# Statistics two steps ahead, weight halves first in their step, down maxima before the down splits

### Which function is being tuned?

```python
x = x + xattn(layernorm(x), ctx_4096)      # fake-quantised q1 @ q2, 2 x 1024 x 2048 rows
x = x + ffn(layernorm(x))

def ffn(x):                                # I = 1024, H = 2048
    x = x.reshape(-1, H).astype(bfloat16)
    qg, sg = dynamic_quant(x, inv_gate)    # xs = x * inv; scale = max|xs| / 127; q = round(xs / scale)
    qu, su = dynamic_quant(x, inv_up)
    gate = (qg @ w_gate.T) * sg * s_wgate
    up = (qu @ w_up.T) * su * s_wup
    inter = clip(silu(gate) * up, -10, 10).astype(bfloat16)
    qi, si = dynamic_quant(inter, inv_inter)
    return (qi @ w_down.T) * si * s_wdown
```

### What was edited?

The statistics of a tile go out four steps ahead in the step count instead of three (tile n+4 in step n), with tile 3 done ahead of `quantise(2)` in step 0; ScalarE's high halves move from the end of their step to near its start; the up splits move from steps 6 to 13 to steps 7 to 14; the second half of the down maxima moves from step 24 to step 21, and the down splits run without a gap in steps 22 to 29. The load of a tile keeps its place and its condition.

```diff
         def x2_ahead(n):
-            return n + 3 if n + 3 < NT else None
+            return n + 4 if n + 4 < NT else None
 
         abs_at = {1: ((2, 0), (2, 1)), 2: ((2, 2), (2, 3)), 4: ((3, 0), (3, 1)), 5: ((3, 2), (3, 3)),
-                  19: ((4, 0), (4, 1), (5, 0), (5, 1)), 24: ((6, 0), (6, 1), (7, 0), (7, 1))}
-        scale_at = {6: 2, 20: 3, 25: 4}
-        split_at = {6 + g: (2, g) for g in range(4)}
-        split_at.update({10 + g: (3, g) for g in range(4)})
-        split_at.update({20 + g: (4 + g // 2, g % 2) for g in range(4)})
-        split_at.update({25 + g: (6 + g // 2, g % 2) for g in range(4)})
+                  19: ((4, 0), (4, 1), (5, 0), (5, 1)), 21: ((6, 0), (6, 1), (7, 0), (7, 1))}
+        scale_at = {6: 2, 20: 3, 22: 4}
+        split_at = {7 + g: (2, g) for g in range(4)}
+        split_at.update({11 + g: (3, g) for g in range(4)})
+        split_at.update({22 + g: (4 + g // 2, g % 2) for g in range(8)})
 ...
@@ def w_abs(p, g):
-                elif n == 20:
-                    act.wait_ge(lo_done, 40)
 ...
@@ def w_hi(p, g):
+                elif n == 32:
+                    act.wait_ge(abs_done, 24)
 ...
@@ ScalarE
             h_bf16(2)
+            silu(0, 0)
+            h_bf16(3)
             for n in range(JOBS):
                 t = n - NT
                 if 1 <= n <= NT:
                     silu(n - 1, 1)
-                if n == 0:
-                    silu(0, 0)
+                if n in split_at:
+                    w_hi(*split_at[n])
                 if t >= 1:
                     cast_qi(t - 1)
 ...
                 for p, g in abs_at.get(n, ()):
                     w_abs(p, g)
-                if n in split_at:
-                    w_hi(*split_at[n])
 ...
@@ VectorE
                 if n == 0:
                     evac(0, 0)
+                    ln2_stats(3)
                 if n + 2 < JOBS:
                     quantise(n + 2)
```

More of the change, by code:

```diff
@@ L87, in build @@
         junk_late = at("abs_junk_late", 176, [P, 4 * CW], u8)
-        junk_down = [at("abs_junk_down0", unit_kb(16), [P, 4 * CW], u8), at("abs_junk_down1", unit_kb(3), [P, 4 * CW], u8)]
+        junk_down = at("abs_junk_down", unit_kb(16), [P, 4 * CW], u8)
         swd_b = at("down_scales_b", c0, [P, NCH, CW], fp32)
@@ L514, in w_abs @@
                     act.wait_ge(lo_done, 32)
-                elif n == 20:
-                    act.wait_ge(lo_done, 40)
                 if n:
                     act.wait_ge(abs_done, n)
-                junk = junk_early if n < 8 else junk_late if n < 16 else junk_down[n // 20]
+                junk = junk_early if n < 8 else junk_late if n < 16 else junk_down
                 nc.scalar.activation(junk[:, :], raw[:, raw_unit(p, g), :], ACT.Abs,
```

### What does the profiler show before the change?

One profiled execution on the slowest core, in us unless ns is written; L12 is line 12 of the kernel. 1 busy time (PEld: TensorE's weight loads), 2 busy tenths in 40 slices (PEclk: granted clock), 3 DMA queues, 4 the chain that ended last, 5 costly groups with the idle time before them and its releaser, 6 DMA issues.

```text
span 1020.2 us, 11521 instructions
## 1 busy us (share of the span) xinstructions
PE 936.4 (92%) x4316; PEld 421.1 (41%) x4316; DVE 640.8 (63%) x922; ACT 410.7 (40%) x306; POOL 280.9 (28%) x253
## 2 busy tenths in 40 slices
PE   1799999999987799989889999989789999999998
PEld 0343444444433344434334444434334444444443
DVE  5776376357794553675757689789879544444444
ACT  3756277284523657646465245537352000000000
POOL 1329365444364233323234321313110000000000
PEclk9999999999999899999998999999899999999999
DMA  8797877949759997645445786334336975563222
GB/s 353 274 403 179 302 291 264 372 128 332 276 180 281 334 278 225 197 133 170 140 117 163 225 289 197 105 113 114 108 88 157 322 260 159 174 186 134 83 83 82
DMA packets 139031, 211.00 MB, mean 207 GB/s; under 512 B 104544, under 2 KB 104544, under 8 KB 121824
## 3 DMA queue, kind: packets, MB, share of 16 engines
q1 hardware_dynamic: 127312, 159.40, 50.0%
q10 hardware_dynamic: 11664, 50.86, 13.5%
HBM read 130.55 MB, written 54.53 MB: 181 GB/s over the span
## 4 chain that ended last, share of the span: by engine, by line
PE 39%; DVE 28%; ACT 12%; issue 10%; POOL 6%; DMA 4%; ACTq 1%; DVEq 0%; POOLq 0%
PE ps L1089 22%; PE ps L1077 10%; DVE w_slots L835 7%; PE ps L1057 6%; DVE small_operands L848 6%; DMA ctx_stage<-in_ctx 4%; DVE small_operands L768 3%; ACT q_i L550 3%; ACT w_slots L532 2%; ACT h_bf L542 2%; POOL x_and_xs_even L679 2%; DVE inter L883 2%; PE ps L1026 2%; ACT q_f L559 2%; DVE gate_or_up L875 1%
## 5 line engine op out<-in xcount | busy, mean ns | idle before, releaser
L1077 PE MATMUL ps<-w_slots,qT_even 128*128 128x512 f16 x1024 | 232.6, 389 | 32.7 <-issue 25.7
L1077 PE MATMUL ps<-w_slots,qT_odd 128*128 128x512 f16 x1024 | 228.2, 384 | 13.1 <-issue 6.9
L1057 PE MATMUL ps<-ctx_slot,q1T 128*128 128x512 f16 x1024 | 228.3, 384 | 9.0 <-DVE q1T L748 6.5
L1089 PE MATMUL ps<-w_slots,qiT 128*128 128x512 f16 x1024 | 221.2, 379 | 0.0
L1077 PEld LDWEIGHTS ps<-w_slots,qT_even 128*128 128x128 f16 x1024 | 101.8, 100 | 162.3 <-issue 39.2
L1077 PEld LDWEIGHTS ps<-w_slots,qT_odd 128*128 128x128 f16 x1024 | 100.6, 99 | 139.3 <-issue 15.8
L1057 PEld LDWEIGHTS ps<-ctx_slot,q1T 128*128 128x128 f16 x1024 | 100.6, 99 | 131.1 <-DVE q1T L748 7.2
L1089 PEld LDWEIGHTS ps<-w_slots,qiT 128*128 128x128 f16 x1024 | 100.2, 98 | 120.8
L835 DVE SCALAR_TENSOR_TENSOR w_slots<-w_raw,small_operands,w_slots 128x1024 f16<-128x1024 f32 x48 | 89.1, 1856 | 68.0 <-ACT w_slots L532 65.5
L908 DVE SCALAR_TENSOR_TENSOR down_tmp<-ps,small_operands,down_scales_b 128x512 f32<-128x512 f32 x64 | 48.1, 751 | 118.7 <-PE ps L1089 118.7
L686 POOL TENSOR_TENSOR x_tile<-x_tile,col_bias 128x512 f32<-128x512 f32 x64 | 89.1, 1417 | 33.4 <-DVE x_tile L794 29.7
(11 more groups left out here) (95 smaller groups left out, 711.5 us busy)
## 6 DMA issues: line engine op xcount, KB each, us to landing
ctx_stage<-in_ctx ACTq DMA_DIRECT2D x32, 1024.0 KB, 7.7
w_raw<-in_w_gu SPq DMA_DIRECT2D x16, 1024.0 KB, 10.5
x_tile<-x_scratch SPq DMA_DIRECT2D x16, 1024.0 KB, 7.4
x_tile<-in_x SPq DMA_DIRECT2D x15, 1024.0 KB, 9.6
out_x<-x_tile SPq DMA_DIRECT2D x15, 1024.0 KB, 5.0
x_scratch<-x_tile SPq DMA_DIRECT2D x12, 1024.0 KB, 7.9
x_and_xs_even<-x_scratch SPq DMA_DIRECT2D x8, 1024.0 KB, 5.3
x_and_xs_odd<-x_scratch SPq DMA_DIRECT2D x8, 1024.0 KB, 6.3
```

The lines of the kernel that those rows point to most:

```text
L1057: last = nc.tensor.matmul(ps[:, bank(g), :], q1T[m][:, k, :], ctx_s[j % 4][:, k, :], start=(k == 0), stop=(k == KT - 1))
L1077: last = nc.tensor.matmul(ps[:, bank(S2 + i), :], qT[n % 2][:, k, :], wsl[:, unit(p, k // 4), hl, k % 4, :], start=(k == 0 and hl == 0), s ...
L1089: last = nc.tensor.matmul(ps[:, bank(S3 + i), :], qiT[t % 8][:, k, :], wsl[:, unit(4 + c, k // 4), hl, k % 4, :], start=(k == 0 and hl == ...
```

### How long did it take before?

| what | before |
|---|---|
| device time, median of 3 | 1022.84 us |
| profiled execution, own time and span | 1022.12 us, 1020.2 us |
| TensorE busy (matmul) | 936.4 us, 92% |
| VectorE, ScalarE, GpSimd busy | 640.8, 410.7, 280.9 us |
| TensorE busy from 280 to 560 us, granted clock | lowest stretch of 20 us: 8.94 us at 0.76 (320 to 340 us) |
| TensorE busy from 640 to 800 us | 37.52, 36.99, 34.49 and 35.27 us of 40 each |
| statistics of a row tile (L768 x4, L771) | 2.46 and 0.26 us |
| one piece of a low half (L835) | mean 1856 ns, shortest about 1.29 us |
| largest value of a row tile (L848), its round on ScalarE (L550), its cast (L559) | 2.28, 2.00, 1.91 us |
| tile made bf16 (L542), `smooth` on GpSimd (L679) | 2.09, 4.09 us |

### What happened to the run time?

The kernel now needs 1.7% more time.

The changed kernel takes 1041.22 us (median of 4 runs, 1038.38 to 1043.47) where the kernel before takes 1022.81 us: a ratio of 1.0173, 95% interval 1.013 to 1.0216. It is slower, since the interval leaves out 1; 1007 us, range 997 to 1020 us, was forecast. The profiled execution took 1039.12 us, its span is 1037.4 us (before 1020.2 us).

A forecast was written before the change was run, and what follows sets the result against it. TensorE needs 13.97 us a step, but VectorE and ScalarE passing work in program order bound split steps. 1022.8 - 16 (up half) - 3 (gate half), with 3 us held back, gave 1007 us, 8 times in 10 between 997 and 1020.

The forecast's parts named there:

- a new loop closes ... 16 us a step: Gate half split steps: statistics of tile n+4 wait for a load sent at tile n+2's rounding, making 16 us a step.
- the term of 2.65 us: Gate half: the low half's time within the predicted loop of 16 us a step, put at 2.65 us.
- 3 us gained: Gate half as a whole: a net gain of 3 us, given with a wide margin.
- five steps at 1 us: Gate half: five split steps gain 1 us each, the loop being 16 us against 17.04 us.
- In the early steps ... some 8 us later, of which TensorE's head start hides part: Early gate steps without a split: loop about 16 us where steps took 14 to 15.6, some 8 us later, partly hidden.
- loads of 7.6 us: Early gate steps: a row tile's load inside the loop was taken to need 7.6 us.
- The strongest way to the other side: Gate half: loads stay at 7.6 us or more, costing 17 us; up half gains 10; 1030 us; slower by over 0.5%: 0.09.
- The last three, without statistics, about 3 each: Gate half: the last three split steps, which take no statistics, gain about 3 us each.
- 16 us gained: Up half: TensorE loses about 20 us there; with 4 us kept as lost, 16 us are gained.
- some 13.5 us of work: Up half split step: with the high half first, VectorE has some 13.5 us of work, just under TensorE's 13.97 us.

### Why was the prediction wrong?

**Main cause: taking the statistics two tiles ahead of the rounding instead of one puts the load of a row tile onto the chain between two roundings.** A row tile lies in one of two buffers, and the load of tile n+4 goes out only when tile n+2 is rounded, in step n. With the statistics of tile n+3 in step n the load had a whole step to land; with those of tile n+4 it is waited for at once, 5 us in every gate step that takes statistics. With this lead of one tile more taken back and all else left in, the kernel took 996.2 us instead of 1041.2 us, and the gate half 238.3 us instead of 285.2 us. The lead put alone into the kernel before made it 1080.3 us.

**The gate half: the step that failed is "a new loop closes ... 16 us a step".** The prediction did see that the statistics would wait for the load, with its 5.1 us. It followed the loop through VectorE's order alone: rounding, load, statistics, low half, evacuation, maximum. ScalarE's order was left out. There the bf16 tile n+4 stands ahead of the high half and the rounding of tile n+3, so that load, statistics, layernorm scalars, bf16 tile, `silu` and high half all lie between two roundings: 18.3 us with a split, and 19.1 us in the steps in which two passes over the weights for their scale (`w_abs`) also stand there. With the bf16 tile alone put back to n+3 the gate half fell from 285.2 us to 256.0 us. The VectorE loop was real, but under-sized: what was left was 17.6 us a split step, not 16, in part because the low halves ran into `smooth`, GpSimd's multiplication of a row tile, and took 4.0 us, not 2.65. In the changed kernel itself the term of 2.65 us was right (2.62 us measured). Sum of the half: 3 us gained were forecast, 27.5 us were lost. The terms given for it (five steps at 1 us, three at 3 us, less some 8 us of which part is hidden) make 6 us gained or more; where the 3 comes from is not said.

**"In the early steps ... some 8 us later, of which TensorE's head start hides part": right in sign, wrong in cause and size.** From the maximum of tile 2 to that of tile 9 VectorE took 125.3 us instead of 105.0 us, 20.3 us more, and TensorE took 18.6 us more from its step 0 to its step 8, so that the larger part of the loss lies here. The delay was put down to loads of 7.6 us. From 300 to 400 us they landed in 5.1 us in the changed kernel, probably since its longer steps crowd the DMA less; what made the steps long was that same loop through ScalarE, with `w_abs` in it. The strongest way to the other side (a slower load, 1030 us) named the right half and the wrong mechanism: no load had to be slow for this.

**"The last three, without statistics, about 3 each": right in sign, too large.** On VectorE these three steps took 37.2 us (533.81 to 570.97, from maximum to maximum). In the kernel before they had taken 40.9 us (506.90 to 547.78) and not three times 17.04, because only the first of them took 17.06 us; the others took 12.1 and 11.7 us. From the start of step 14 to that of step 17 TensorE took 43.1 us instead of 47.8 us: 4.7 us gained where 9 were forecast.

**The up half: "16 us gained", measured 9.3 us.** The direction was right: VectorE's wait of 3.35 us for ScalarE went to nothing. The forecast of "some 13.5 us of work" took the low halves at 3.70 us, as they were before. But they had been late enough to meet only the tail of `smooth`; started at once, they meet all of it and take 6.32 us. The wait for ScalarE turned into a wait for GpSimd, and a step went from 16.85 to 16.0 us, not to TensorE's 13.97. With `smooth` moved behind the low halves these took 2.66 us again, but the next product took 4.11 us instead of 0.69 us, and the time stayed at 1040.2 us. With `smooth` started beside VectorE's first maximum the 15 up steps fell from 218.95 to 210.8 us and the kernel to 1031.9 us; the whole up half was then 17.4 us shorter than before the change, about the 16 us of the forecast. So the term at fault in this half is the collision of the two engines, whose size depends on what VectorE does in the 4.1 us of `smooth`.

**What was not separated:** in the 26.6 us that the change without its lead gains, the early high halves, the shifted splits and the earlier down maxima were not timed one by one. About 19.4 us of it lies in the gate half (257.75 - 238.32); there the trace shows VectorE's wait of 5.42 us for the high half gone and the two low halves at 2.62 us instead of 4.99 us in each split step, which argues for the early high halves but doesn't time them alone. In the up half eight steps shorter by 0.85 us would make 6.8 of the 9.3 us, an estimate; the rest stays open.

### What carries over to other kernels?

A longer lead needs a buffer for it. Where the load of tile n+4 waits for tile n+2 to leave the buffer, ask for the statistics of n+3 at most, or the load's 5 us become part of every step, as here. When a wait is inserted in one engine's program order, follow it through the order of every engine that takes the result, not only the one that waits: here the second engine's order (ScalarE's) made 29 of the 47 us that the extra tile of lead costs in the gate half. And before counting a removed wait as gained, look at what runs on GpSimd at the time to which the VectorE work moves.

### What did the runs show of the hardware?

`smooth` on GpSimd (fp32 out, from a bf16 and an fp32 tile in on-chip memory) and some operations of VectorE don't run at the same time: in the cases of this kind below, the one that comes second ends later, by about what the first still had to run. In the changed kernel's up step the first low-half piece starts at 729.50 us, `smooth` at 730.05 us, and `smooth` takes 4.68 us instead of 4.09; the second piece takes 4.93 us instead of 1.28 and ends 1.1 us after `smooth`. In the up half of the kernel before a piece takes 2.31 us at most: `smooth` has a head start of 2.9 us and little of it is left. In its gate half, with a head start of 1.56 us, the two pieces take 4.99 us. These are the lines for the low halves of the changed kernel (durations in ns, least, median, most) over 712 to 760 us, and for the rounding to int8 in the kernel with `smooth` beside the maxima:

```profile
L834 DVE SCALAR_TENSOR_TENSOR w_slots<-w_raw,small_operands,w_slots x6: 1277/3101/4934, 713.5 to 746.9; 128x1024 f16<-128x1024 f32 x6
```

```profile
L899 DVE TENSOR_SCALAR qi_i<-gate_or_up,small_operands x3: 3075/3077/3080, 717.0 to 746.4; 128x1024 int8<-128x1024 f32 x3
```

Held up were: the low half (two tiles read), the product of gate and up (two tiles), the rounding fp32 to int8 (one tile). The product ends at 739.00 us behind a `smooth` that ends at 738.45 us, the rounding at 734.75 us behind one that ends at 734.20 us: 0.55 us after it each, near the 0.69 and 0.75 us that they take alone. Not held up beside `smooth`: the maximum (1.22 us; it started first, but `smooth` kept its 4.10 us) and, in the kernel with the bf16 tile put back, the layernorm statistics, which ran from 503.66 us beside a `smooth` from 503.59 us at 676 ns each.

It works the other way too, on small operations: GpSimd's first layernorm scalar, 128 x 1, takes 1.09 us instead of 0.19 us when the first low-half piece has started 0.17 us before it (493.74 and 493.91 us); it ends at 495.0 us, as that piece of some 1.3 us does.

The Trainium skill, page "SBUF — State Buffer", section "Who interferes with whom", describes this: VectorE and GpSimd share a pair of ports, which is an exclusive lock for a whole instruction; VectorE's operations with two inputs in that memory contend with GpSimd's reads, a `tensor_scalar` can contend through its two-port mode, and `tensor_reduce` never does on this chip. By that rule moving `smooth` to where VectorE takes maxima should help, and the int8 rounding between them may still wait. The trace agrees: 1.22 us for the maximum, 3.08 us for the rounding, and low halves of 6.32 us against 2.66 us. That the rounding is in the two-port mode is not shown by a run here, only that it waits.
